# A two-layer network on 8 cores: low-rank weights made during the blocks, another order of the set-up, every word with its own place, softplus corrections on GpSimd

## The chip, the cores and the metric

The kernel runs as one program on all 8 cores of one Trainium2 chip. Each core has TensorE (PE), VectorE (DVE), ScalarE (ACT), GpSimd (POOL) and SyncE (SP), which issues almost all DMAs. The metric is the device time in microseconds of the slowest core for one execution. Of one execution there is a profile, taken on core 1, the slowest there.

## The reference

The input is 2 batches of 2048 tokens, 256 wide; only the parts that the change touches are quoted.

```python
xn = _layernorm(x);  s = _L0_attn_ref(xn, ...);  g = _silu(_L0_ffn_ref(xn, ...));  x = x + s * g     # layer 0
xn = _layernorm(x);  s = _L1_attn_ref(xn, ...);  g = _silu(_L1_ffn_ref(xn, ...));  x = x + s * g     # layer 1
# in _L0_attn_ref, a state-space scan over the tokens:
xc = _silu(conv4(x @ in_proj) + conv_b);  dt, Bm, Cm = split(xc @ x_proj_w)
dt = softplus(dt @ dt_proj_w + dt_proj_b)
h = exp(dt * A) * h + dt * Bm * x_t;   y = sum(h * Cm)
# in _L1_ffn_ref, six linear layers with quantized weights and a low-rank part:
w = (q / 7.5 - 1) * repeat(scale, 16);   out = x @ w.T + bias + (x @ la.T) @ lb.T
```

## The kernel before

Each core owns 256 of the 2048 tokens of each batch. Its scan needs the state that all earlier tokens leave, so each core first runs through up to 1792 earlier tokens of both batches (masked by the row `real`, which is 0 where there is none) and makes from them only the state. This is done in 8 **blocks** of 448 tokens (k = 0 to 7, four for each batch). Then come the core's **own tokens**, two chunks of 128 tokens of both batches, with the whole of both layers. So the program has three stages: the **set-up** (weights are loaded, three are quantized, the first block is prepared), the blocks, and the own tokens, whose first operations already stand between the steps of block 7.

**A block** is 32 steps (16 states n, two halves h of the 512 inner channels). In a step ACT makes two decays `pdecay` = exp(A * `plater`) (L879), into three buffers in PSUM; the product `pwb` = `pdrive` * row n of B comes from POOL (L788, a row spread over the partitions by a DMA, `pbrow`) or, for 4 of the 16 states (`wide_of(k)`), from DVE (L1010, the row spread by a matmul of PE, L721); and DVE multiplies decay and product and sums over the tokens (L1019, two to a step, each with an accumulator read). `pwb` has 8 buffers, so POOL can be up to 8 steps ahead of DVE; ACT can be 3 decays ahead.

**The front of the next block** is done meanwhile, as named words, g = 0 to 3 being a group of 128 channels: `xhat` (normalize, POOL L770, for block 1 in the set-up ACT L800), `xT` (transpose, PE), `u` (ACT L821), `real` (mask, POOL L779), `half`g (input projection, PE L902), `xi`g (copy, ACT L814), `conv`g (PE L909, 4 matmuls), `xc`g (silu, ACT L838, with a table load before and behind the four), `xp` (PE L916, DVE L978), `dt`g (PE L919, then ACT abs L848), `relu`g (DVE L986), `exp`g, `one`g, `ln`g, `cor`g (ACT L856, L860, L864, L868), `sum`g (PE L928, four matmuls that add the four parts of the softplus), `later`g (DVE L995 and L996, a running sum) and `w`g (DVE L1001, which writes `pdrive` for the next block). The correction `cor`g replaces 1 + e by 1 - (1 + e) = -e, with e = exp(-|z|). `stats` (DVE L938) and `small` (POOL L758) are the means and variances, done for several blocks at once.

**The order.** Every engine runs its instructions in the order in which they were written. For the blocks a word has a place, counted in steps; `placed` sorts words and steps by it. The places are one list for each engine (`BEFORE_ACT` and so on) with a shift for each block (`LATE_TOKENS`, `LATE_CONV`, `LATE_CHAIN`), the silus at `SILU_AT[k]`. A DVE product stands right before the step that uses it. PE has no steps of its own there: its words are only sorted. In the own tokens the order is a text for each engine (`PE_TAIL` and so on); what stands between its first bars goes into the steps of block 7.

**The low-rank weights** `w_l` are made in the set-up: ACT turns the whole numbers into q/7.5 - 1 (L2249, three layers at a time), POOL multiplies by the scales (L2193), PE makes la.T @ lb.T (L2300) and DVE adds it (L2409, six times). ACT, PE and SP wait for the last of these before the blocks or what follows them.

Of the kernel before, what the change touches and what calls it, by code (L numbers as in the profile page):

```python
# [182 lines left out]
LATE_CONV = {2: 8.5, 3: 7, 4: 5, 5: 3, 6: 1}
LATE_CHAIN = {1: 10, 2: 7, 3: 5, 4: 3, 5: 1}
# [2321 lines left out]
```

## Time and profile before

| | us |
|---|---|
| median of 3 runs | 856.85 (856.13 to 864.53) |
| the profiled execution | 854.75 |
| its span on core 1, from first to last instruction | 852.9 |
| spans of the 8 cores | 847.4 to 852.9 |
| busy: DVE, PE, ACT, POOL | 697.4 (82%), 627.7 (74%), 616.4 (72%), 588.4 (69%) |
| DMA | 50.03 MB, 59 GB/s on the average |

The span leaves 1.9 us of the execution's own time outside. Busy time is an average over three stages: the set-up ends and the first step begins at 83 us, block 7 ends at 600 us, and the own tokens take the rest. Overlapping instructions of one engine (DVE's L1019 above all) are counted once in the tables by stretch.

### The profile page before, as it was taken

The numbers are of one execution on the slowest core, as the hardware profiler recorded it, in microseconds if no ns is written. First come the engines' busy times: TensorE is split into PE (matmuls) and PEld (weight loads), VectorE is DVE, ScalarE is ACT, GpSimd is POOL, SyncE is SP. The second block draws the span as 40 slices with busy tenths as digits, with TensorE's granted clock in tenths as the row PEclk, the third lists the DMA queues.
The fourth block names the chain that finished last, engine by engine and source line by source line (L and its number), as shares of the span: only waits on it lengthen the run. The fifth ranks groups of instructions, "written<-read, shape, count | busy, mean of one in ns | idle before, by whom it ended". The sixth has DMA issues, their size and how long they took to land. (4 is left out here: it accounts for less than half of the span.)

```text
span 852.9 us, 8836 instructions; the slowest of 8 cores (847.4 to 852.9 us)
## 1 busy us (share of the span) xinstructions
PE 627.7 (74%) x1903; PEld 341.5 (40%) x1903; DVE 697.4 (82%) x1656; ACT 616.4 (72%) x1194; POOL 588.4 (69%) x427
## 2 busy tenths in 40 slices
PE   2799968878788789769769762261656687588997
PEld 1455423334233334224224221120544565467765
DVE  4979988889787888887888899889899989868145
ACT  3284896897896997895996997877756866366335
POOL 2443996995994986786886887986855966473122
PEclk9988969969968969978979777575778599879999
DMA  7711454363211122221111111110111111201000
GB/s 168 198 58 33 90 143 72 44 203 55 55 55 45 54 45 58 41 47 38 47 45 42 46 56 56 43 43 27 56 56 38 51 50 38 62 25 38 1 0 25
DMA packets 42905, 50.03 MB, mean 59 GB/s; under 512 B 10391, under 2 KB 37459, under 8 KB 42852
## 3 DMA queue, kind: packets, MB, share of 16 engines
q1 hardware_dynamic: 41250, 49.44, 22.1%
q10 hardware_dynamic: 1602, 0.02, 0.1%
q8 instruction: 16, 0.26, 0.1%
q14 instruction: 37, 0.30, 0.1%
HBM read 48.63 MB, written 0.82 MB: 58 GB/s over the span
## 5 line engine op out<-in xcount | busy, mean ns | idle before, releaser
L788 POOL TENSOR_TENSOR pwb<-pdrive,pbrow 128x896 f32<-128x896 f32 x192 | 395.5, 2088 | 98.1 <-DVE pwb L1019 56.0
L879 ACT ACTIVATE y_ps<-plater,aneg 128x448 f32<-128x448 f32 x342 | 207.0, 624 | 65.6 <-DVE pwb L1019 59.9
L1019 DVE SCALAR_TENSOR_TENSOR pwb<-y_ps,pwb 128x448 f32<-128x448 f32 x342 | 203.2, 619 | 36.6 <-ACT y_ps L879 33.3
L879 ACT ACTIVATE unit<-plater,aneg 128x448 f32<-128x448 f32 x170 | 106.0, 624 | 21.8 <-DVE pwb L1019 21.8
L1019 DVE SCALAR_TENSOR_TENSOR pwb<-unit,pwb 128x448 f32<-128x448 f32 x170 | 105.3, 620 | 20.1 <-ACT unit L879 18.7
L1628 POOL TENSOR_TENSOR drive<-wx,rows 128x1024 f32<-128x1024 f32 x32 | 75.4, 2356 | 37.8 <-DVE unit L1861 28.5
L1861 DVE TENSOR_TENSOR_SCAN unit<-unit,drive 128x512 f32<-128x512 f32 x64 | 76.1, 1217 | 10.7 <-ACT unit L1355 7.2
L909 PE MATMUL bank<-pxi,pdiag 128*128 128x448 f32 x192 | 79.9, 562 | 0.0
L721 PE MATMUL unit<-pxp,ident 16*128 16x448 f32 x64 | 38.0, 677 | 53.1 <-DVE pwb L1010 53.1
L1010 DVE TENSOR_TENSOR pwb<-pdrive,unit 128x896 f32<-128x896 f32 x64 | 66.5, 1080 | 0.0
L902 PE MATMUL bank<-pu,w_in 128*128 128x452 f32 x96 | 48.7, 641 | 19.0 <-DVE pdrive L1001 15.0
L1107 PE MATMUL y_ps<-ident,hc 128*128 128x128 f32 x256 | 41.1, 317 | 22.1 <-DVE hc L1869 22.1
L1355 ACT ACTIVATE unit<-dt,aneg 128x256 f32<-128x256 f32 x128 | 55.0, 470 | 1.9 <-DVE carry L2450 1.1
L909 PEld LDWEIGHTS bank<-pxi,pdiag 128*128 128x128 f32 x192 | 37.9, 199 | 40.5 <-issue 40.1
L928 PE MATMUL bank<-psoft,ident 128*128 128x448 f32 x96 | 49.3, 599 | 0.0
L1107 PEld LDWEIGHTS y_ps<-ident,hc 128*128 128x128 f32 x256 | 35.0, 164 | 29.5 <-DVE hc L1869 26.4
L1869 DVE TENSOR_TENSOR hc<-unit,rows 128x512 f32<-128x512 f32 x64 | 42.0, 680 | 0.7
L721 PEld LDWEIGHTS unit<-pxp,ident 16*128 16x128 f32 x64 | 10.8, 209 | 77.9 <-issue 76.9
L928 PE MATMUL bank<-pdrive,ident 128*128 128x448 f32 x48 | 28.2, 675 | 12.0 <-ACT psoft L864 12.0
L902 PEld LDWEIGHTS bank<-pu,w_in 128*128 128x128 f32 x96 | 19.9, 217 | 42.7 <-DVE pdrive L1001 18.7
L919 PE MATMUL bank<-pxp,w_dt 16*128 16x448 f32 x48 | 29.0, 726 | 10.7 <-DVE pxp L978 10.4
L1362 ACT ACTIVATE carry<-unit 128x4 f32<-128x4 f32 x61 | 9.8, 168 | 35.6 <-DVE hc L1869 35.4
(376 smaller groups left out, 1309.7 us busy)
## 6 DMA issues: line engine op xcount, KB each, us to landing
pbrow<-before_rows SPq DMA_DIRECT2D x96, 224.0 KB, 3.3
rows<-rows_scratch SPq DMA_DIRECT2D x32, 256.0 KB, 3.3
px<-in_before_dram SPq DMA_DIRECT2D x13, 448.0 KB
w_f<-in_L_attn_ffn_w_dram SPq DMA_DIRECT2D x2, 1024.0 KB
w_l<-in_L_ffn_qweights_dram SPq DMA_DIRECT2D x1, 1536.0 KB, 10.8
lora_scale<-in_L_ffn_scales_dram SPq DMA_DIRECT2D x2, 768.0 KB, 13.5
w_in<-in_L_attn_in_proj_w_dram SPq DMA_DIRECT2D x2, 512.0 KB, 6.8
w_qkv<-attn_in_proj_weight_dram SPq DMA_DIRECT2D x1, 768.0 KB
```

The costliest lines, as they stand in the source:

```text
L721: nc.tensor.matmul(pwide[:, 0:BLK], ident[0:NS, n:n + 1].to_broadcast([NS, P]), pxp[k % 2][0:NS, :], start=True, stop=True).then_inc(b_pe, 1)
L788: nc.gpsimd.tensor_tensor(dst, w, row, ALU.mult).then_inc(b_wb_pool, 1)
L879: nc.scalar.activation(pdecay[q % NDEC][:, 0:BLK], plater[k % 2][:, g, 0:BLK], ACT.Exp, scale=aneg[:, g, n:n + 1]).then_inc(b_decay, 1)
L902: last = t.matmul(pbank[f"conv{g}", k][:, 0:BLKX], w_in[:, j, g * P:(g + 1) * P], pu[:, j, :], start=(j == 0), stop=(j == KD - 1))
L909: last = t.matmul(pbank[name, k][:, 0:BLK], pdiag[:, g, tap, :], pxi[:, g, NTAP - 1 - tap:NTAP - 1 - tap + BLK], start=(tap == 0), stop=(t ...
L928: last = t.matmul(pbank[f"dt{g}", k][:, 0:BLK], one[:, :], part, start=(n == 0), stop=(n == 3))
L1010: v.tensor_tensor(*wb_operands(both), ALU.mult).then_inc(b_wb_dve, 1)
L1019: v.scalar_tensor_tensor(pwb[s % NWB][:, j, :], pdecay[(2 * s + j) % NDEC][:, 0:BLK], 1.0, pwb[s % NWB][:, j, :], ALU.mult, ALU.mult, accu ...
L1107: last = t.matmul(y_ps[j][:, g * P:(g + 1) * P], hc[n % NPROD][:, g * B + j, :], ident[:, :], start=False, stop=(n == NS - 1), is_transpos ...
L1355: last = a_.activation(u[:, k * TOK:(k + 1) * TOK], dt[p][:, g, :], ACT.Exp, scale=aneg[:, g, n:n + 1])
L1628: g_.tensor_tensor(drive[n % 2][:, :, :].rearrange("p (g b) t -> p g b t", b=B), wx[p][:, :, :].rearrange("p g (b t) -> p g b t", b=B), ro ...
L1861: v.tensor_tensor_scan(u[:, :], u[:, :], d, 0.0, ALU.mult, ALU.add).then_inc(S["scan_done"], 1)
```

## The change

It has six parts.

1. **Tables.** Every word gets a place of its own for every block (`ACT_AT`, `PE_AT`, `DVE_AT`, `POOL_AT`, `WIDE`, `WIDE_AT`), and DVE's products are words too (`PROD_AT`).
2. **Corrections.** `cor`g of blocks 1 to 7 becomes a `tensor_scalar` on POOL (128x448); block 0's stay on ACT.
3. **Low-rank weights.** `dequant`i (ACT) and `scaled`i (POOL), one layer at a time, stand between the steps of blocks 0 to 5; `fold`i stands in block 7: PE adds the weight itself (by the identity) and la.T @ lb.T in PSUM, and ACT copies the sum back. DVE has no part in it.
4. **Buffers and loads.** The scales now lie in `w_qkv` and `w_f1` and the low-rank factors in `w_f2`, so these three weights are loaded only in the own tokens (`late0` to `late2`, 2.8 MB), behind `fold5`.
5. **Set-up.** `real` is loaded by SP, not by ACT, and PE waits for it alone; ACT makes `pdiag` after `u`, not first; `w_in` is loaded behind the first quantized weight; the first four turned weights are copied later.
6. **Waits.** The waits for the last low-rank weight (`add5`) go, except one on PE before the own tokens.

```diff
-BEFORE_ACT = [("u", -25), ("xi0", -14.5), ("near", -12), ...
-              ("exp1", 11), ("cor0", 11), ("one1", 12), ...
-LATE_CONV = {2: 8.5, 3: 7, 4: 5, 5: 3, 6: 1}
+PE_AT = {
+    "conv0": (-12, -3.3, -4.8, -6.8, -8.8, -8.8, -7.8),
...
+    "sum2": (26.8, 26, 24, 22, 20, 19, 18),
...
+POOL_AT = {
...
+    "cor0": (25.6, 23, 21, 19, 17, 16, 16),
...
+            if name[:3] == "cor":
+                g = int(name[3])
+                pool.wait_ge(*marked(f"ln{g}", k))
+                nc.gpsimd.tensor_scalar(pcor[:, g, :], pcor[:, g, :], -1.0, 1.0, ALU.mult, ALU.add).then_inc(b_pool, 1)
+                return
+            if name == "scaled":
+                wl = w_l[:, k, :, :].rearrange("p k o -> p (k o)")
+                pool.wait_ge(*copied(f"dequant{k}"))
+                pool.wait_ge(lora_in, LORA_IN)
+                nc.gpsimd.tensor_tensor(wl, wl, lora_scale[k // 3][:, k % 3 * KD * D:(k % 3 + 1) * KD * D], ALU.mult)\
...
+            if name[:4] == "fold":
+                i = int(name[4:])
...
+                t.matmul(unit[2][:, :], ident[:, :], w_l[:, i, :, :].rearrange("p k o -> p (k o)"), start=True, stop=False,
+                         skip_group_check=True)
+                for k in range(KD):
+                    last = t.matmul(unit[2][:, k * D:(k + 1) * D], la_raw[r, i % 3, k * P:(k + 1) * P], lb_raw[r, i % 3, :],
+                                    start=False, stop=True, skip_group_check=True)
...
+                a_.activation(w_l[:, i, :, :].rearrange("p k o -> p (k o)"), unit[2][:, :], ACT.Copy).then_inc(w_out_done, 1)
...
-        SET_UP_ACT = [("diag", 0), *((f"xhat{t}", 0) for t in range(NTILE)), ("u", 0), ("near", 0),
-                      *((f"xi{g}", 0) for g in ALL), *((f"xc{g}", 0) for g in ALL),
+        SET_UP_ACT = [*((f"xhat{t}", 0) for t in range(NTILE)), ("u", 0), ("diag", 0),
+                      ("xi0", 0), ("xi1", 0), ("near", 0), ("xi2", 0), ("xi3", 0), *((f"xc{g}", 0) for g in ALL),
...
-                pe.wait_ge(first_in, 16 * len(load_first))
+                pe.wait_ge(front_in, 16 * len(load_front))
...
-                lora_scaled(0)
-                lora_scaled(1)
...
-                act.wait_ge(w_out_done, out_of("add5"))
...
-                for i in range(NLIN):
-                    fold_added(i)
```

**ACT at the start of the set-up.** `pdiag` is `diag`, `preal` the spread `real`, `pu` is `u`, `pxi` is `xi`.

Before:

```order
L2235 DMA plater<-in_real_dram 1x1796
L2235 DMA cw<-in_L_attn_conv_w_dram 128x4x4
L2235 DMA g1c<-in_L_attn_ln_g_dram 128x2x1
L2235 DMA b1c<-in_L_attn_ln_b_dram 128x2x1
L2235 DMA cb<-in_L_attn_conv_b_dram 128x4x1
L2236 ACT_TABLE_LOAD
L807 ACTIVATE pdiag<-ident,cw 128x128 x16
L2241 ACTIVATE preal<-unit 128x512
L2241 ACTIVATE preal<-y_ps 128x512 x2
L2241 ACTIVATE preal<-unit 128x260
L800 ACTIVATE px<-px,psm 113x256 x4
L821 ACTIVATE pu<-unit,b1c,g1c 128x452
```

Now:

```order
L2354 DMA g1c<-in_L_attn_ln_g_dram 128x2x1
L2354 DMA b1c<-in_L_attn_ln_b_dram 128x2x1
L2354 DMA cw<-in_L_attn_conv_w_dram 128x4x4
L2354 DMA cb<-in_L_attn_conv_b_dram 128x4x1
L2355 ACT_TABLE_LOAD
L2360 ACTIVATE preal<-unit 128x512
L2360 ACTIVATE preal<-y_ps 128x512 x2
L2360 ACTIVATE preal<-unit 128x260
L895 ACTIVATE px<-px,psm 113x256 x4
L918 ACTIVATE pu<-unit,b1c,g1c 128x452
L918 ACTIVATE pu<-bank,b1c,g1c 128x452
L902 ACTIVATE pdiag<-ident,cw 128x128 x16
```

The 16 `pdiag` move from the first place to behind `u`, and the load of `real` goes to SP.

**PE in block 2**, with the front of block 3 (`sum1` to `sum3`) and of block 4 (`half0`, `half1`, `conv0`). Rows with `pdrive1` begin a `sum`.

Before:

```order
L928 MATMUL bank2<-pdrive1,ident 128x448
...
L928 MATMUL bank2<-psoft,ident 128x448
L902 MATMUL bank1<-pu,w_in 128x452 x2
L902 MATMUL bank2<-pu,w_in 128x452 x2
L909 MATMUL bank1<-pxi,pdiag 128x448 x4
L928 MATMUL unit2<-pdrive1,ident 128x448
...
L721 MATMUL unit1<-pxp,ident 128x448
L928 MATMUL bank0<-pdrive1,ident 128x448
```

Now:

```order
L1023 MATMUL bank2<-pdrive1,ident 128x448
...
L1023 MATMUL bank2<-psoft,ident 128x448
L997 MATMUL bank1<-pu,w_in 128x452 x2
L997 MATMUL bank2<-pu,w_in 128x452 x2
L1023 MATMUL unit2<-pdrive1,ident 128x448
...
L799 MATMUL unit1<-pxp,ident 128x448
L1023 MATMUL bank0<-pdrive1,ident 128x448
...
L1004 MATMUL bank1<-pxi,pdiag 128x448 x4
```

`conv0` (the four with `pdiag`) moves from ahead of `sum2` to behind `sum3`. The same holds in blocks 0, 1, 3, 4 and 5.

**POOL at the end of block 0.** The rows with `psoft` are the corrections of block 1 (`cor1`, `cor2`, `cor3`), the rows with `psm` are `small`.

Before:

```order
L788 TENSOR_TENSOR pwb<-pdrive,pbrow 128x896 x3
L758 TENSOR_TENSOR psm<-pmv,epsc 113x20
L758 TENSOR_TENSOR psm<-psm,mhalf 113x20
...
L758 TENSOR_TENSOR psm<-psm 113x20
L788 TENSOR_TENSOR pwb<-pdrive,pbrow 128x896 x3
```

Now:

```order
L845 TENSOR_SCALAR psoft<-psoft 128x448
L836 TENSOR_TENSOR psm<-pmv,epsc 113x20
L836 TENSOR_TENSOR psm<-psm,mhalf 113x20
...
L836 TENSOR_TENSOR psm<-psm 113x20
L878 TENSOR_TENSOR pwb<-pdrive,pbrow 128x896
L845 TENSOR_SCALAR psoft<-psoft 128x448
L878 TENSOR_TENSOR pwb<-pdrive,pbrow 128x896
L851 TENSOR_TENSOR w_l<-w_l,w_qkv 128x512
L845 TENSOR_SCALAR psoft<-psoft 128x448
L878 TENSOR_TENSOR pwb<-pdrive,pbrow 128x896 x6
```

Two of the corrections and the first `scaled` now stand behind `small`, ahead of the products of block 1.

## Rows read from the trace of the kernel before

**Rows 1.** Busy us (instructions) of each engine by stretch, clock, DMA share, GB/s.

```profile
0.00:83.00 83.00, 61.44 (x189) 32.81 (x190) 65.33 (x88) 38.82 (x84) 30.68 (x42) 0.94 0.45 114
83.00:154.00 71.00, 61.53 (x144) 27.00 (x144) 62.09 (x188) 56.81 (x102) 61.96 (x44) 0.87 0.44 95
154.00:600.00 446.00, 309.64 (x686) 132.66 (x684) 378.58 (x1082) 372.28 (x669) 363.20 (x210) 0.80 0.21 55
600.00:852.00 252.00, 195.12 (x887) 149.01 (x887) 191.37 (x301) 148.51 (x341) 132.57 (x134) 0.87 0.12 37
```

**Rows 2.** Waits of DVE from 83 to 600 us: total, times, longest.

```profile
DVE pwb L1019 <- ACT y_ps L879: 33.3, 27, 3.0
DVE pwb L1019 <- ACT unit L879: 18.7, 22, 2.9
DVE plater L995 <- PE bank L928: 11.6, 8, 3.9
DVE pwb L1019 <- POOL pwb L788: 4.0, 5, 1.3
DVE plater L995 <- PE unit L928: 3.4, 2, 3.2
DVE plater L996 <- issue: 2.9, 2, 2.5
```

**Rows 3.** Timeline of the set-up: start, duration, engine, and idle before.

```profile
14.26 4.79 ACT L807 ACTIVATE pdiag<-ident,cw 128x128 f32<-128x128 f32 x16 [9.70 <-DMA cb<-in_L_attn_conv_b_dram]
14.52 2.28 DVE L2359 TENSOR_REDUCE small<-gate_raw 88x128 f32<-88x2048 f32 x1 [7.02 <-DMA gate_raw<-in_L_ffn_w_gate_dram]
24.94 0.73 ACT L821 ACTIVATE pu<-unit,b1c,g1c 128x452 f32<-128x452 f32 x1 [1.92 <-PE bank L895]
...
41.06 1.22 DVE L2386 TENSOR_SCALAR mark<-mark 88x2048 f32<-88x2048 f32 x1
...
53.18 0.62 DVE L978 TENSOR_TENSOR pxp<-bank,preal 48x448 f32<-48x448 f32 x1 [2.40 <-PE bank L916]
...
56.73 7.49 POOL L2193 TENSOR_TENSOR w_l<-w_l,lora_scale 128x1536 f32<-128x1536 f32 x2
...
60.94 4.02 DVE L2386 TENSOR_SCALAR mark<-mark 128x1408 f32<-128x1408 f32 x1
...
78.61 0.68 DVE L2409 TENSOR_TENSOR w_l<-w_l,y_ps 128x512 f32<-128x512 f32 x1
...
83.44 0.62 DVE L1019 SCALAR_TENSOR_TENSOR pwb<-y_ps,pwb 128x448 f32<-128x448 f32 x1 [0.86 <-POOL pwb L788]
```

**Rows 4.** DMA issues of the page: KB each, median us to landing.

```profile
w_f<-in_L_attn_ffn_w_dram SPq DMA_DIRECT2D x2, 1024.0 KB
...
w_in<-in_L_attn_in_proj_w_dram SPq DMA_DIRECT2D x2, 512.0 KB, 6.8
```

**Rows 5.** Groups of ACT and POOL from 83 to 600 us: busy, mean ns, idle before.

```profile
L868 ACT ACTIVATE psoft<-psoft 128x448 f32<-128x448 f32 x28 | 15.8, 564 | 0.0
L788 POOL TENSOR_TENSOR pwb<-pdrive,pbrow 128x896 f32<-128x896 f32 x190 | 391.4, 2088 | 85.1 <-DVE pwb L1019 56.0 <-DVE pdrive L1001 24.6 <-DVE plater L995 3.2
L770 POOL TENSOR_SCALAR px<-px,psm 113x256 f32<-113x256 f32 x24 | 13.2, 554 | 0.0
```

**Rows 6.** Timeline of POOL in block 0.

```profile
116.54 6.15 POOL L788 TENSOR_TENSOR pwb<-pdrive,pbrow 128x896 f32<-128x896 f32 x3
122.66 0.21 POOL L758 TENSOR_TENSOR psm<-pmv,epsc 113x20 f32<-113x20 f32 x1
...
132.21 2.10 POOL L788 TENSOR_TENSOR pwb<-pdrive,pbrow 128x896 f32<-128x896 f32 x1
```

**Rows 7.** Timeline of block 2, between `cor2` and `later2` of block 3.

```profile
262.73 4.30 PE L909 MATMUL bank<-pxi,pdiag 128*128 128x448 f32 x8
263.11 0.56 ACT L864 ACTIVATE psoft<-psoft 128x448 f32<-128x448 f32 x1
266.87 0.92 PE L928 MATMUL unit<-pdrive,ident 128*128 128x448 f32 x2
270.07 0.15 DVE L995 COPY plater<-plater 128x1 f32<-128x1 f32 x1 [3.19 <-PE unit L928]
```

More of the change, by code:

```diff
@@ L194 @@
-SILU_AT = {1: 12, 2: 8, 3: 6, 4: 4, 5: 2, 6: 2, 7: 2}
+ROWS_AT = {1: NS - 2}
+ACT_AT = {
+    "u": (-25, -15, -16, -20, -22, -24, -25),
+    "xi0": (-1, -6, -7.5, -9.5, -11.5, -11.5, -14.5),
+    "near": (-12, -3.5, -5, -6.5, -9, -9, -12),
[23 rows of a table added]
+    "set": (29.3, 31, 29, 27, 25, 24, 23),
+}
+PE_AT = {
[18 rows of a table added]
+}
+DVE_AT = {
[13 rows of a table added]
+    "low": (30.9, 33, 31, 30, 27, 26, 25),
+}
+POOL_AT = {
[4 rows of a table added]
+    "real": (-13, -4.5, -7, -9, -11, -11, -14),
[4 rows of a table added]
+}
+WIDE = (
+    (3, 6, 10, 14),
+    (0, 4, 8, 13),
+    (3, 7, 12, 15),
+    (2, 5, 10, 14),
+    (1, 4, 10, 14),
+    (1, 4, 9, 13),
+    (1, 5, 9, 13),
+    (2, 6, 9, 13),
+)
@@ new lines @@
+WIDE_AT = (
+    (-15, -7.5, 14, 22),
+    (-3.4, 2, 12, 20),
+    (1, 8, 18, 24),
+    (-2, 4, 13, 22),
+    (-4, 2, 14, 22),
+    (-4, 2, 12, 20.75),
+    (-4, 4, 12, 18),
+    (-2, 6, 8, 20),
+)
+PROD_AT = (
[8 rows of a table added]
+)
+ONCE_AT = (
+    (20.75, 44, 84, 84, 116, 116),
+    (31.75, 54, 95, 127, 159, 162),
+    (2, 7, 13, 19),
+    (29,),
+)
+ACT_ONCE = [(at, ("dequant", i)) for i, at in enumerate(ONCE_AT[0])]
+POOL_ONCE = [(at, ("scaled", i)) for i, at in enumerate(ONCE_AT[1])] + [(ONCE_AT[3][0], ("small", 2))]
@@ L196, in there @@
+DVE_ONCE = [(at, ("stats", 4 + i)) for i, at in enumerate(ONCE_AT[2])]
 def there(chunk):
@@ L611, in program @@
                 ("pe", b_pe, 0, SET_UP_PE + pe_steps),
-                ("act", b_act, 0, SET_UP_ACT + placed(BEFORE_ACT, (), SET_UP_ACT)),
-                ("dve", b_dve, 0, SET_UP_DVE + placed(BEFORE_DVE, DVE_ONCE)),
-                ("pool", b_pool, 0, SET_UP_POOL + placed(BEFORE_POOL, POOL_ONCE, SET_UP_POOL + TOKENS))):
+                ("act", b_act, 0, SET_UP_ACT + placed(ACT_AT, ACT_ONCE, SET_UP_ACT)),
+                ("dve", b_dve, 0, SET_UP_DVE + placed(DVE_AT, DVE_ONCE + PRODUCTS)),
+                ("pool", b_pool, 0, SET_UP_POOL + placed(POOL_AT, POOL_ONCE, SET_UP_POOL + TOKENS))):
             for name, k in order:
-                if name not in ("step", "near", "set", "low"):
+                if name not in ("step", "near", "set", "low", "product", "dequant", "scaled"):
                     first_ += MARKS.get(name, 1)
@@ L1006, in dve_state @@
             k, n, h = s // NSTEP, s % NSTEP // NPAIR, s % NPAIR
-            if on_dve(s) and h == 0:
-                for both in range(s, s + NPAIR):
-                    wait_wb(dve, both)
-                    v.tensor_tensor(*wb_operands(both), ALU.mult).then_inc(b_wb_dve, 1)
             if on_dve(s):
@@ L2111, in program @@
                   *(f"fold{n}" for n in range(NLIN)))
-        COPIED = ("real0", "real1", "real2", "real3", "dequant0", "dequant1")
+        COPIED = ("real0", "real1", "real2", "real3", *(f"dequant{i}" for i in range(NLIN)))
         def turn_bank(what):
@@ L2162, in _ @@
                     loads(load_gate[:1], gate_in)
+                    loads(load_w_in, first_in)
                     loads(load_gate[1:], small_in)
```

175 lines of the change are left out of this document (75 added, 100 removed), and 71 rows, old and new, of tables (ACT_AT, BEFORE_ACT, DVE_AT, PE_AT).

## The prediction, made before the run

> **What bounds the kernel now.** I read first the table by stretch [rows 1]: set-up 83 us, block 0 71 us, blocks 1 to 7 446 us, own tokens 252 us. The set-up and the blocks are what the change touches, 600 of 853 us. In the blocks no engine is full, and three are close: DVE, ACT and POOL are busy 378.6, 372.3 and 363.2 of 446 us. So the blocks are bound by DVE together with what it waits for, and the reader is to look next at its waits from 83 to 600 us [rows 2]: 52.0 us for decays of ACT (33.3 + 18.7), 17.9 us for the sums of PE (11.6 + 3.4, and 2.9 that the view calls "issue": it ends behind a sum as well), 4.0 us for products of POOL. POOL itself sat idle for 85.1 us ahead of its products, nearly all of it because DVE had not freed a buffer or had not written the next `pdrive` [rows 5]: it has room. ACT in turn waited for DVE to free decays, so it has room on the average and none at single places: its lead is 3 decays, about 1.7 us. The longest of the waits for ACT, 2.9 and 3.0 us, are the silus with their two table loads, which the change leaves where they were within half a step.
>
> Last I read the set-up as a timeline [rows 3]. DVE has work almost without a gap from 14.52 us, when the first quantized weight has landed, to the last low-rank sum, which begins at 78.61 us with five more behind it, up to the first step at 83.44 us. DVE's list is what ends the set-up, so only what shortens or starts that list counts there.
>
> **Set-up: -13 us.** The terms are on DVE. (a) The first quantized weight is loaded ahead of `w_in`. `w_in` had landed 6.8 us after its issue [rows 4], at about 8.8 us, and the weight at 14.52 [rows 3], 5.7 us later: the gain lies between 0 and 5.7, I take 4, as `w_in` is the smaller of the two. (b) DVE waited 2.40 us for PE's `xp` [rows 3]. ACT no longer waits until 14.26 us for its last small load before it can copy the spread row, and the 4.79 us of `pdiag` come behind `u`, where PE needs some 8 us for the halves anyway; `u`, at 24.94 before, is about 8 us earlier, more than (a), so the wait goes: 2.4. (c) `relu0` and `relu1` no longer wait for the copies ahead of ACT's `dt`: 1.5 by estimate, given back at `relu3`, behind which the copies now stand (2 us). (d) The `mark` of 128x1408 took 4.02 us, while POOL was multiplying by the scales for 7.49 us; the like one of 88x2048 took 1.22 [rows 3], which by columns is 0.84. POOL has nothing there now: 3.2. (e) The six low-rank sums, from 78.61 to 0.86 us ahead of 83.44, are gone: 4.0. Together 4 + 2.4 - 0.5 + 3.2 + 4.0 = 13.1. The first step would begin at 70 to 71 us, between 69 (all of a) and 75 (none of it).
>
> The Trainium skill (SBUF — State Buffer, the section on the two separate sides) says that VectorE and GpSimd share one pair of ports, locked for a whole instruction. That agrees with (d) and would have the whole excess of the 4.02 us go with the neighbour; the sum stays as it is.
>
> **Block 0: about 0.** POOL loses its lead. Before, it had begun its products 6 us ahead of DVE, which was still adding; now both begin within a few us, and POOL's chain decides: up to `cor3` it makes 24 products, `small`, four `xhat`, `scaled0` and four corrections. A product is 6.15 / 3 = 2.05 us, `small` took from 122.66 to 132.21 = 9.6 [rows 6], `xhat` 0.55 [rows 5], `scaled` a sixth of 7.49 = 1.25 [rows 3]. For a correction the nearest row is `xhat`, the same operation on 256 columns: 0.55 us is the floor, 0.55 x 448 / 256 = 0.97 the ceiling; I take 0.82, nearer to the ceiling since columns are most of it. 49.2 + 9.6 + 2.2 + 1.3 + 3.3 = 65.6 us, and a little for `real`. Then come `sum3` (3 us, [rows 7]), `later3`, `w3` and the last three steps, some 5 us. Begun at 66 to 70 us that ends block 0 at about 141 to 142 us, 71 us after the first step, as before. Range -3 to +4.
>
> **Blocks 1 to 7, PE: -12 us.** In block 2 `ln2` of ACT was ready at 263.7 us, but PE had `conv0` in hand from 262.73 to 266.87, then did `sum2`, and DVE waited 3.19 us for it [rows 7]. `conv0` now stands behind `sum3` in blocks 0 to 5. Waits of this kind are the 17.9 us of [rows 2], 3 of them in block 0; of the remaining 15, I take 12 as gone. Range 5 to 15. What is late next is the correction on POOL, priced below. `conv0` itself is not needed before the silus of the next block, most of a block later, so its delay costs nothing.
>
> **Blocks 1 to 7, ACT: -6 us.** 28 corrections leave ACT: 15.8 us busy [rows 5], some 13 us of its pitch. Six `dequant` come (0.5 us each by the 564 ns of the correction, [rows 5]) and six copies of `fold` in block 7, 3 us each: net 7. Without the silus, the waits for ACT are 52 - 7 x 2.9 = 32 us. Each is the price of two or three softplus words in a row, but DVE reaches only part of them; I take 6 us, between 0 and 13.
>
> **Blocks 1 to 7, POOL: +3 us.** 28 corrections x 0.82 = 23 us, bounded by 15 and 27, and six `scaled`, 7.5 us: 30 us against an idle time of 85.1 [rows 5], of which the shorter blocks eat another 18. It stays positive, so POOL doesn't become the bound. But a correction now stands behind a product of 2.05 us on POOL's queue and `sum`g, `later`g and `w`g wait for it. I take 2 to 3 us in all, with a range of 0 to 12.
>
> The Trainium skill (GPSIMD Engine Reference, key points) speaks against this part: for elementwise work VectorE is about twice as fast as GpSimd. The trace agrees as far as it goes, with 554 ns for 256 columns on POOL beside 564 ns for 448 on ACT [rows 5]. Its section on elementwise cycles gives 1.03 cycles per element with one input, an estimate of 0.38 us for the body of a correction at 1.2 GHz; by that the 28 cost some 11 us of POOL instead of 23, and the forecast moves by less than 2 us.
>
> **Own tokens: +2 us.** The six `fold` take PE perhaps 10 us of block 7, where it is mostly idle, and ACT 3 us: +1. The three late loads are 2.8 MB on the queue of the rows of B and C (their sizes: [rows 4]). Rows are asked for about four states ahead, so 5 us more for one of them is mostly covered: +1, range 0 to 8. Nothing else there changes.
>
> **The sum.** -13 + 0 - 12 - 6 + 3 + 2 = -26 us. Against the profiled execution, 854.75 us (span 852.9 and 1.9 outside), that is 828.8. The median of the runs is 856.85, 2.1 above that execution, of which I add nothing, since their lowest is 856.13 and a new order has its own spread: **829 us**, with 821 to 838 as this case's own range.
>
> **Rivals.** *The blocks gain more* (0.17). The waits for ACT shrink by all the 13 us that it is relieved of, the PE waits by all 15, and the late loads are hidden: -13 - 15 - 13 + 0 + 1 = -40, so 815 us. For it: all places are free now, so the products of DVE can cover other waits too. Against it: the silus' waits are untouched.
>
> *POOL eats the gain of the blocks* (0.20). If POOL's idle time is not where it is needed, its work of 24 x 2.05 + 3.3 + 2.2 + 1.3 + 0.4 = 56.4 us for a block, plus `sum3` and `w3` (4.7 us) and the wait for the next `pdrive`, sets blocks of 62 to 63 us, near the 63.7 of now (446 / 7). Then only the set-up stays: 854.75 - 13 + 1 = 843 us, 838 to 848. For it: three engines within 4% of each other. Against it: 85 us of idle time on POOL.
>
> *No change within 1%* (0.06): in addition half of the set-up's gain is lost, since the loads and not DVE's list decide: about 853.
>
> *Slower: corrections late for the sums* (0.06). On ACT a correction cost 0.47 us of pitch; on POOL it can wait for a product, 2.05, and take 0.82: 2.4 us later. Where PE and DVE already stand waiting, all of it is seen: 28 x 2.4 = 67 us, so 829 + 67 - 3 = 893. It becomes slower than now once each correction costs DVE 1 us on the average (26 / 28). Against it: POOL is up to 8 steps ahead, and its corrections stand about 6 steps behind their `ln`g in the count of steps, so both should be reached at about the same time; for it: block 0, where POOL has no lead and `cor2` and `cor3` stand behind `small`.
>
> **How the numbers follow.** The forecast has a chance of 0.51, the rivals 0.17, 0.20, 0.06 and 0.06. The range reaches from 814 to 846: it takes in the middle of both neighbours and leaves out the outer half of the first, the two last, and little more. A run of this kernel can tell 1% (8.6 us) from no change. Faster by more than that means under 848.3: 0.88. Same: 0.06. Slower: 0.06.
>
> **What would show it.** The first step of DVE (the scalar_tensor_tensor of `pwb`) at 70 to 71 us, with the `mark` of 128x1408 at about 0.9 us and no low-rank sum ahead. Block 0 ending about 12 us earlier than 154, the last one about 27 earlier than 600. DVE's waits behind the sums under 6 us in all, those for ACT at 44 to 48, for POOL at 5 to 10. A correction on POOL of 0.8 to 1.0 us. The own tokens within 3 us of 252. I would be wrong if DVE waited for sums as long as before with POOL's correction, not PE's `conv0`, as the last to come; if POOL's idle time fell under 20 us; or if the first weight landed no earlier.

## The result and the profile after

The changed kernel takes 835.5 us, the median of 4 runs (833.66 to 846.2), against 860.69 (856.13 to 865.09) before: ratio 0.970, interval 0.963 to 0.977. The forecast was 829 us, with 814 to 846 as its range.

In some executions of every one of these kernels two or more cores show a lower granted clock in the own tokens and are some 10 us longer there; executions without such cores took 853.6 to 857.8 us before (14 of them, median 855.7) and 833.7 to 838.3 changed (6, median 835.4), so some 20 of the 25 us between the two medians above are the change's own, a ratio of 0.976.

In the profiled execution, of 846.2 us, cores 0 and 1 took 268 us for the own tokens and the others 253 to 257, so the profile after is read on core 7, with a span of 835.3 us. The table by stretch answers to [rows 1]; the columns are the same.

```profile
0.00:81.00 81.00, 63.39 (x176) 32.36 (x177) 58.17 (x82) 37.82 (x85) 20.24 (x40) 0.92 0.45 117
81.00:152.60 71.60, 55.52 (x127) 23.84 (x126) 61.63 (x187) 54.58 (x96) 66.54 (x47) 0.83 0.32 86
152.60:578.70 426.10, 317.26 (x727) 139.48 (x725) 377.22 (x1083) 368.79 (x656) 382.10 (x241) 0.82 0.22 52
578.70:835.30 256.60, 193.34 (x887) 148.46 (x887) 193.50 (x301) 148.64 (x341) 132.81 (x134) 0.87 0.16 48
```

The set-up is only 2 us shorter, block 0 is 1 us longer, blocks 1 to 7 take 426 us instead of 446, and in them POOL is now the busiest engine (382 us, DVE 377).

One core says little of a few us, since the loads land at other times on each. The next table therefore has means over the 8 cores, worked out from each core's timeline: when POOL's first product starts, when DVE's first step starts (b0), when block 0 ends, and how long blocks 1 to 7 take. Each row is a kernel of this study; the names are those of the experiments below.

| mean of 8 cores, us | POOL's first product | b0 | end of block 0 | blocks 1 to 7 | end of block 7 |
|---|---|---|---|---|---|
| before | 76.3 | 82.2 | 152.2 | 444.6 | 596.7 |
| changed | 75.3 | 79.9 | 151.2 | 426.1 | 577.3 |
| changed, again | 75.3 | 79.8 | 151.2 | 426.0 | 577.3 |
| b_no_adds | 76.5 | 79.3 | 152.5 | 444.2 | 596.7 |
| b_conv_late | 77.0 | 82.9 | 151.2 | 435.8 | 587.0 |
| b_two | 77.0 | 83.0 | 157.7 | 437.6 | 595.3 |
| a_cor_act | 74.4 | 78.9 | 149.0 | 436.3 | 585.3 |
| a_no_lora | 74.7 | 79.3 | 150.2 | 424.1 | 574.3 |
| a_w_in_first | 77.2 | 81.7 | 152.9 | 425.6 | 578.5 |
| a_xi_late | 75.3 | 77.5 | 151.0 | 426.0 | 577.0 |
| a_turns_early | 72.7 | 77.3 | 148.6 | 426.3 | 575.0 |
| a_small_late | 74.8 | 79.3 | 149.7 | 435.3 | 585.0 |
| a_start | 70.0 | 73.9 | 147.1 | 425.1 | 572.3 |
| a_start_small | 69.3 | 73.3 | 146.4 | 425.9 | 572.3 |

The two profiles of the changed kernel agree within 0.1 us in all columns. The waits of DVE from 81 to 578.7 us (in total, times, longest) answer to [rows 2]:

```profile
DVE pwb L1112 <- ACT y_ps L974: 35.0, 27, 4.9
DVE plater L1092 <- PE bank L1023: 9.8, 8, 3.7
DVE pwb L1112 <- ACT unit L974: 8.3, 10, 2.9
DVE pwb L1112 <- POOL pwb L878: 8.3, 8, 1.4
```

The waits for ACT fell from 52.0 to 43.3 us, of which 4.9 are a single one ahead of the first step, which was not there before; those behind sums fell from 17.9 to 9.8, of which 5.2 are in block 0; those for POOL rose from 4.0 to 8.3. In blocks 1 to 7 PE now stands 22.0 us ahead of its sums until POOL has made a correction, but DVE waits only 4.6 us behind sums there. Next come the groups of POOL and ACT in the same stretch (busy, mean ns, idle before), which answer to [rows 5]:

```profile
L878 POOL TENSOR_TENSOR pwb<-pdrive,pbrow 128x896 f32<-128x896 f32 x190 | 392.2, 2094 | 37.3 <-DVE pwb L1112 21.0 <-DVE pdrive L1098 15.8 <-DVE plater L1092 0.4
L845 POOL TENSOR_SCALAR psoft<-psoft 128x448 f32<-128x448 f32 x28 | 16.0, 571 | 5.1 <-ACT psoft L963 5.0
L860 POOL TENSOR_SCALAR px<-px,psm 113x256 f32<-113x256 f32 x24 | 13.3, 567 | 0.0
```

POOL's idle time ahead of its products fell from 85.1 to 37.3 us. A correction takes 571 ns there. The timeline of the set-up, in order of time, answers to [rows 3]:

```profile
13.40 2.28 DVE L2455 TENSOR_REDUCE small<-gate_raw 88x128 f32<-88x2048 f32 x1 [5.14 <-DMA gate_raw<-in_L_ffn_w_gate_dram]
49.59 0.61 DVE L1077 TENSOR_TENSOR pxp<-bank,preal 48x448 f32<-48x448 f32 x1
55.89 0.89 DVE L2482 TENSOR_SCALAR mark<-mark 128x1408 f32<-128x1408 f32 x1
60.71 0.68 DVE L1083 TENSOR_SCALAR pdrive<-bank,dtb 128x448 f32<-128x448 f32 x1 [2.35 <-ACT psoft L945]
74.50 1.08 DVE L1093 TENSOR_TENSOR_SCAN plater<-pones,bank 128x448 f32<-128x448 f32 x1 [2.08 <-issue]
75.51 0.38 PE L2415 MATMUL y_ps<-ident,down_raw 128*64 128x128 f32 x2
76.04 0.39 ACT L2349 ACTIVATE w_d<-y_ps 64x256 f32<-64x256 f32 x1
76.51 8.21 POOL L878 TENSOR_TENSOR pwb<-pdrive,pbrow 128x896 f32<-128x896 f32 x4 [27.84 <-ACT w_d L2349]
79.82 0.55 ACT L909 ACTIVATE pxi<-unit 128x452 f32<-128x452 f32 x1 [0.83 <-PE unit L997]
80.27 1.19 ACT L974 ACTIVATE y_ps<-plater,aneg 128x448 f32<-128x448 f32 x2
81.04 0.62 DVE L1112 SCALAR_TENSOR_TENSOR pwb<-y_ps,pwb 128x448 f32<-128x448 f32 x1 [4.94 <-ACT y_ps L974]
```

The `mark` is as short as forecast and no low-rank sum is left, yet DVE stands 4.9 us ahead of its first step. Another list ends the set-up: PE's sums, then the turned pieces of `w_d` behind them, their copies on ACT (up to 76.4), and only then POOL's first product, since the raw weights lie where the products go. It was so in the kernel before too, on core 1 (the last copy of `w_d` on ACT, then POOL's first product):

```profile
76.69 0.39 ACT L2230 ACTIVATE w_d<-y_ps 64x256 f32<-64x256 f32 x1
77.16 6.17 POOL L788 TENSOR_TENSOR pwb<-pdrive,pbrow 128x896 f32<-128x896 f32 x3 [12.95 <-DVE plater L992]
```

In the changed kernel DVE's first step waits for a decay that stands behind the copies `xi0` and `xi1`. At the end of block 0 (POOL and DVE) the rows answer to [rows 6]:

```profile
129.95 3.55 POOL L836 TENSOR_TENSOR psm<-psm,mhalf 113x20 f32<-113x20 f32 x1
134.68 2.08 POOL L878 TENSOR_TENSOR pwb<-pdrive,pbrow 128x896 f32<-128x896 f32 x1
136.74 0.56 POOL L845 TENSOR_SCALAR psoft<-psoft 128x448 f32<-128x448 f32 x1
142.70 0.15 DVE L1092 COPY plater<-plater 128x1 f32<-128x1 f32 x1 [3.68 <-PE bank L1023]
```

`cor2` comes behind `small` and a product, and DVE waits 3.7 us for its sum. In block 2 (PE and DVE; they answer to [rows 7]) `conv0` now stands behind all sums, and `later2` doesn't wait:

```profile
262.11 0.91 PE L1023 MATMUL unit<-psoft,ident 128*128 128x448 f32 x2
264.44 0.15 DVE L1092 COPY plater<-plater 128x1 f32<-128x1 f32 x1
267.01 3.17 PE L1004 MATMUL bank<-pxi,pdiag 128*128 128x448 f32 x8
```

### The profile page after: what moved, and what is told of

It reads as the page before. It is cut to its first block and busy times, and to the rows that moved or that the text cites. A ratio compares the mean times of both kernels' runs of the same rounds, so it can differ in the third digit from the quotient of the medians.

```text
span 844.4 us, 8861 instructions; the slowest of 8 cores (828.9 to 844.4 us)
## 1 busy us (share of the span) xinstructions
PE 645.1 (76%) x1915; PEld 354.7 (42%) x1915; DVE 691.6 (82%) x1650; ACT 608.8 (72%) x1176; POOL 601.5 (71%) x459
## 3 DMA queue, kind: packets, MB, share of 16 engines
q1 hardware_dynamic: 41252, 49.45, 28.5%
## 5 line engine op out<-in xcount | busy, mean ns | idle before, releaser
L1004 PE MATMUL bank<-pxi,pdiag 128*128 128x448 f32 x192 | 75.6, 541 | 0.5 <-DVE pst L1033 0.5
L1199 PE MATMUL y_ps<-ident,hc 128*128 128x128 f32 x256 | 43.1, 329 | 22.9 <-DVE hc L1987 22.9
L997 PE MATMUL bank<-pu,w_in 128*128 128x452 f32 x96 | 45.2, 601 | 13.4 <-DVE pdrive L1098 10.8
L799 PE MATMUL unit<-pxp,ident 16*128 16x448 f32 x64 | 35.5, 637 | 23.2 <-DVE pwb L1057 23.2
L1014 PE MATMUL bank<-pxp,w_dt 16*128 16x448 f32 x48 | 34.3, 856 | 24.5 <-DVE pxp L1077 16.3
L1004 PEld LDWEIGHTS bank<-pxi,pdiag 128*128 128x128 f32 x192 | 35.9, 189 | 37.9 <-issue 35.9
L1199 PEld LDWEIGHTS y_ps<-ident,hc 128*128 128x128 f32 x256 | 37.0, 170 | 30.2 <-DVE hc L1987 26.6
L1023 PE MATMUL bank<-pdrive,ident 128*128 128x448 f32 x48 | 30.2, 719 | 16.3 <-POOL psoft L845 16.3
L1023 PEld LDWEIGHTS bank<-psoft,ident 128*128 128x128 f32 x96 | 21.8, 227 | 23.8 <-issue 23.8
## 6 DMA issues: line engine op xcount, KB each, us to landing
w_f<-in_L_ffn_scales_dram SPq DMA_DIRECT2D x1, 768.0 KB, 13.1
```

The costliest lines, as they stand in the source:

```text
L997: last = t.matmul(pbank[f"conv{g}", k][:, 0:BLKX], w_in[:, j, g * P:(g + 1) * P], pu[:, j, :], start=(j == 0), stop=(j == KD - 1))
L1004: last = t.matmul(pbank[name, k][:, 0:BLK], pdiag[:, g, tap, :], pxi[:, g, NTAP - 1 - tap:NTAP - 1 - tap + BLK], start=(tap == 0), stop=(t ...
L1023: last = t.matmul(pbank[f"dt{g}", k][:, 0:BLK], one[:, :], part, start=(n == 0), stop=(n == 3))
L1199: last = t.matmul(y_ps[j][:, g * P:(g + 1) * P], hc[n % NPROD][:, g * B + j, :], ident[:, :], start=False, stop=(n == NS - 1), is_transpos ...
```

## The experiments

Eleven edited kernels ran, and the changed kernel once more; names that begin with b_ are edits of the kernel before, those with a_ of the changed one. A few us are read from the table of stretches above and not from the time.

**b_conv_late**: `conv0` alone.

```diff
 PLACED_AT = {..., ("xi3", 1): 4.5,
+             ("conv0", 2): -3.3, ("conv0", 3): -4.8, ("conv0", 4): -6.8, ("conv0", 5): -8.8, ("conv0", 6): -8.8,
+             ("conv0", 7): -7.8}
```

> The kernel before, with one edit: conv0 of blocks 2 to 7 takes the places of the changed kernel on PE, behind sum3 of the block before it. By the prediction's PE term, the waits of DVE behind the sums (14.8 us in blocks 1 to 7) shrink by 12 and nothing else gets late: ratio 0.986, about 845 us where before has 857. After the traces of before and after (14.8 against 4.6 us) I expect 10 of them here, ratio 0.988. Rival: the sums then wait for ACT's ln and cor instead, since in this kernel ACT still makes the corrections; then the waits move to ACT and the ratio stays over 0.995.

Measured: 844.76 us where before had 855.95, ratio 0.9875 (0.9805 to 0.9946). Blocks 1 to 7 are 8.8 us shorter, and block 7 ends 9.7 us earlier. The waits of DVE in blocks 1 to 7 (core 3):

```profile
DVE pwb L1021 <- ACT y_ps L881: 39.3, 27, 3.0
DVE pwb L1021 <- ACT unit L881: 17.2, 20, 2.9
DVE pwb L1021 <- POOL pwb L790: 1.6, 2, 0.9
DVE plater L997 <- PE bank L930: 1.1, 2, 0.9
```

The waits behind sums went from 14.8 us to 1.3 (with 0.2 that the view calls "issue"), and the waits for ACT grew from 47.9 to 56.5: of 13.5 us a part came back as waits for decays. ACT itself now stands 9.7 us at its `xi` copies until PE has made the halves, against 0.8 before. The term holds in direction, with 8.8 us in place of 12.

**a_cor_act**: the corrections back on ACT, all else as changed.

```diff
 ACT_AT = {
+    "cor0": (20.41, 18.01, 17.01, 14.26, 12.01, 11.01, 11.01),   # and cor1 to cor3 behind exp2, exp3, ln3
 POOL_AT = {
-    "cor0": (25.6, 23, 21, 19, 17, 16, 16),
```

> The changed kernel with the corrections of blocks 1 to 7 back on ACT, each right behind exp of the next group, everything else in its new place. If the move to POOL is what took 11.6 us from DVE's waits for ACT, they come back in large part (+7 to +11) and the waits for POOL (4.3 us more than before) and the late sum2 of block 0 (3.7) go: +2 to +6 us net, ratio to before 0.973 to 0.977. Rival: the new places alone did it; then this kernel is 0 to 5 us faster than the changed one, since POOL's chain in block 0 is 2.3 us shorter and no correction waits for a product: ratio 0.964 to 0.970.

Measured: 846.0 us, ratio 0.989 (0.982 to 0.996), where the changed kernel has 0.970. Blocks 1 to 7 are 10.2 us longer, block 0 is 1.3 us shorter (70.1 against 71.4). Neither theory had so much. With the corrections on ACT and the new places DVE waits, in blocks 1 to 7 on core 0:

```profile
DVE pwb L1112 <- ACT y_ps L974: 32.2, 28, 2.9
DVE plater L1092 <- PE bank L1023: 10.2, 7, 3.1
DVE pwb L1112 <- ACT unit L974: 10.1, 11, 2.9
DVE pwb L1112 <- POOL pwb L878: 4.7, 5, 1.4
```

42.3 us for ACT and 13.1 behind sums (10.2, 0.3, and 2.6 that end in "issue"), against 36.3 and 4.6 in the changed kernel: more than half of the loss is in sums that wait for ACT's chain of softplus words, not in decays. PE stands 28.5 us ahead of its sums for ACT's corrections there, against 22.0 us for POOL's in the changed kernel. The corrections stood at one set of places on ACT; others were not tried.

**b_two**: the kernel before with these two edits and nothing else.

```diff
 PLACED_AT = {...              # conv0 as in b_conv_late
-BEFORE_ACT = [..., ("cor0", 11), ... ("cor1", 14), ... ("cor2", 17), ... ("cor3", 19), ...
+BEFORE_POOL = [..., ("cor0", 16), ("cor1", 19.75), ("cor2", 22), ("cor3", 24)]
```

> The kernel before with two edits only: conv0 behind sum3 as in b_conv_late, and the corrections of blocks 1 to 7 on POOL, about 5 steps behind their old places on ACT. The set-up, the low-rank weights and all other places stay. Theory: these two edits are nearly the whole gain. The first was worth 11 us (855.95 to 844.8), the second 10.5 (846.0 against 835.5 with it undone), so 834 to 837 us on a chip where before has 856 to 857: ratio 0.975 to 0.978, with blocks 1 to 7 at 426 to 430 us. Rival: the move to POOL pays only together with places of their own for every word; then it gives 0 to 5 us here: ratio 0.982 or more.

Measured: 853.86 us, ratio 0.9916 (0.987 to 0.996), and block 7 ends only 1.4 us earlier than before: the rival was right. The move by itself even costs time. Against b_conv_late the corrections on POOL cost 6.4 us in block 0 and 1.8 in the later ones. Block 0 on core 1 (DVE, then PE, then POOL):

```profile
143.30 0.15 DVE L1003 COPY plater<-plater 128x1 f32<-128x1 f32 x1 [8.08 <-PE bank L936]
```
```profile
137.31 1.86 PE L936 MATMUL bank<-pdrive,ident 128*128 128x448 f32 x2 [3.29 <-POOL psoft L779]
```
```profile
129.91 3.55 POOL L761 TENSOR_TENSOR psm<-psm,mhalf 113x20 f32<-113x20 f32 x1
136.69 1.09 POOL L779 TENSOR_SCALAR psoft<-psoft 128x448 f32<-128x448 f32 x2
```

Two corrections stand behind `small`, and one sum is 8.1 us late. This is the mechanism of the prediction's slower rival, at one place. In blocks 1 to 7 of the same core the relief of ACT buys nothing in all:

```profile
DVE pwb L1027 <- ACT y_ps L887: 36.5, 22, 3.0
DVE pwb L1027 <- ACT unit L887: 16.3, 21, 2.9
...
ACT pxi L822 <- PE bank L910: 11.1, 7, 1.9
ACT pxi L822 <- PE unit L910: 4.1, 3, 1.8
...
POOL psoft L779 <- ACT psoft L876: 23.6, 14, 3.1
```

DVE's waits for ACT are 52.8 us, 3.7 less than in b_conv_late, but those behind sums are 5.6 us (3.8, and 1.8 that end in "issue") instead of 1.3. ACT gets ahead and then stands 15.2 us at its `xi` copies, which wait for PE's halves (9.7 of it already in b_conv_late); POOL stands 23.6 us waiting for `ln`. In the changed kernel, with halves, copies and corrections at places of their own, ACT stands 1.6 us at `xi` (core 7), POOL 5.0 for `ln`, and DVE waits 36.3 us for ACT. So behind `conv0` neither the move to POOL nor the other new places give anything by themselves: blocks 1 to 7 take 444.6 us before, 435.8 with `conv0` alone, 437.6 with the move as well, 436.3 with all places and no move, and 426.1 with all of it. The new places include those of DVE's products and which four states DVE makes them for; which of the places matter beside the move was not tried apart, nor were other places for the corrections in b_two.

**b_no_adds**: the kernel before with the low-rank products and sums cut down.

```diff
 # the six sums of DVE; the products of PE likewise
-                    v.tensor_tensor(wl, wl, turn_bank(f"fold{i}")[:, :], ALU.add)
+                    v.tensor_tensor(wl[:, 0:4], wl[:, 0:4], turn_bank(f"fold{i}")[:, 0:4], ALU.add)
```

> The kernel before with the six low-rank products of PE and the six sums of DVE cut down to 4 columns each (it leaves the low-rank part of layer 1 out; all waits stay). The prediction's term (e) says 4.0 us of set-up: first step at 79.3 instead of 83.4, and the whole program 4 us faster, ratio 0.995. The theory drawn from the traces: POOL can't begin its products before the last turned weight is copied (77 us in the kernel before) and block 0 then belongs to POOL's chain, so the first step moves by 4 us, but the end of block 0 by at most 1: block 0 grows from 70.5 to 74 us, ratio 0.999.

Measured: ratio 1.0016 (0.9978 to 1.0054). The first step comes 2.9 us earlier, block 0 ends at 152.5 us instead of 152.2, and POOL's first product starts at 76.5 in place of 76.3. On core 1 it is released by the copy of `w_d` and not by DVE:

```profile
76.04 4.12 POOL L788 TENSOR_TENSOR pwb<-pdrive,pbrow 128x896 f32<-128x896 f32 x2 [13.78 <-ACT w_d L2230]
```

The low-rank sums on DVE had cost nothing: the prediction's term (e), 4.0 us, is refuted, and the second theory holds.

**a_xi_late**: the first decays ahead of `xi0` and `xi1`.

```diff
-    "xi0": (-1, -6, ...      "xi1": (0, -3, ...
+    "xi0": (1.5, -6, ...     "xi1": (2.5, -3, ...
```

> The changed kernel with xi0 and xi1 of block 1 at 1.5 and 2.5 steps, as in the kernel before, instead of ahead of the first decays of ACT. In the trace the first step (81.0 us on core 7) waits 4.9 us for its decay, which stands behind these two copies, and they for PE's halves. Theory one, the decay ends the set-up: first step at 78.7, and 2.3 us off the time. Theory two, block 0 belongs to POOL, whose first product begins at 76.5 either way: first step at 78.7, block 0 longer by as much, 0 to 0.5 us off the time.

Measured: first step 2.4 us earlier (77.5), end of block 0 0.2 us earlier. The waits of DVE for POOL in block 0 went from 1.1 us to 6.9 (core 7):

```profile
DVE pwb L1112 <- POOL pwb L878: 6.9, 5, 2.6
```

So block 0 belongs to POOL's chain. The timed ratio, 0.982 (0.977 to 0.987), is higher than the changed kernel's 0.970. The difference isn't in the stretches that the edit touches, as block 7 ends 0.3 us earlier than in the changed kernel; what is left is the own tokens, which the edit leaves as they were and which took 253 to 264 us on the cores of this profile.

**a_turns_early**: where PE turns the weights.

```diff
-                    if name == "sum0":
+                    if (name, k) == ("dt0", 0):
                         turns(0, 4)
-                    if name == "sum3":
+                    if name == "sum0":
                         turns(4, 8)
```

The copies on ACT move likewise.

> The changed kernel with the turned pieces of w_g ahead of dt0 and those of w_u ahead of sum0 on PE and ACT, as near as can be to where they were before. PE has 3.6 us of idle time ahead of dt0, and none from there to the last turned piece at 75.9. If PE's list ends the set-up (sums, then the turned w_d, then its copy, then POOL's first product), all of this moves 2.4 us earlier: POOL's first product at 74.1, the end of block 0 and of the program 2.4 us earlier. If DVE's list ends it, as the prediction had it, nothing moves, since DVE's own work is the same: 0.

Measured, as the first theory had it: POOL's first product 2.6 us earlier, the end of block 7 2.3 us earlier. The timed ratio, 0.977 (0.970 to 0.985), can't tell it from the changed kernel. PE's list ends the set-up, not DVE's.

**a_w_in_first**: `w_in` ahead of the first weight again.

```diff
-                    loads(load_gate[:1], gate_in)
                     loads(load_w_in, first_in)
+                    loads(load_gate[:1], gate_in)
```

> The changed kernel with w_in loaded ahead of the first quantized weight again. The prediction gave this swap 4 us (a). The traces show the weight landing 1.1 us earlier only and w_in taking 12.6 us instead of 6.8, as if both shared the same time. By that theory the first step moves 1 us later or not at all: 0 to +1.1 us. By the prediction's term it would be 4 us later: ratio to before 0.975.

Measured: 839.53 us, ratio 0.9785 (0.970 to 0.987), an interval that overlaps the changed kernel's. On the mean of the cores the first weight's reduction starts at 14.95 us instead of 12.69, and POOL's first product 1.9 us later. The swap is worth about 2 us at the start of block 0, between what the two theories said, and 1.2 us at the end of block 7.

**a_no_lora**: the spread low-rank work cut to 4 columns.

```diff
-                a_.activation(wl, wl.bitcast(I32), ...
+                a_.activation(wl[:, 0:4], wl[:, 0:4].bitcast(I32), ...       # scaled and fold likewise
```

> The changed kernel with dequant, scaled and fold cut down to 4 columns each (it leaves the low-rank part of layer 1 out, its words and waits stay where they are). It prices the work that was moved out of the set-up. The prediction has 3 us of ACT's and 7.5 us of POOL's time for it in the blocks and +1 in block 7: if POOL's chain in block 0 decides (scaled0 stands ahead of cor3), 1.3 us go there, and 1 to 4 us in the later blocks: 2 to 5 us faster, ratio 0.964 to 0.968. Rival: it is hidden everywhere but in block 0, 1 us.

Measured: 834.73 us, ratio 0.9741 (0.969 to 0.979), not to be told from the changed kernel. By the stretches block 7 ends 3.0 us earlier, within the 2 to 5 that were expected: 1.0 us by the end of block 0, 0.9 in block 1, 0.6 in block 2, 0.8 in block 7, where the folds stand, and nothing in the others. So most of this work is hidden, but not all. The own tokens take 254.1 us on the median core, against 254.8 and 255.1 in the two profiles of the changed kernel and 252.8 before: at most 1 us of what they take more is this work's.

**a_small_late**: `small` from step 29 to 40.

```diff
-    (29,),
+    (40,),
```

> The changed kernel with small (9.6 us on POOL) at step 40 instead of 29, so in block 1 and behind the corrections of block 1. In block 0 sum2 and sum3 wait for cor2 and cor3 on POOL, which stand behind small: DVE idles 3.7 and 1.3 us. Theory: both waits go and block 0 takes 67 instead of 71.5 us; in block 1 POOL has to make up 9.6 us with little lead, which gives back 0 to 3: 2 to 5 us faster. Rival: POOL has no lead in block 1 and all comes back there: 0.

Measured: ratio 0.991 (0.988 to 0.995), and block 7 ends 7.7 us later than in the changed kernel. Block 0 gets 1.0 us shorter, block 1 9.5 us longer (68.0 against 58.5). In block 0 (core 7) DVE's waits behind sums fell from 5.2 us to 2.4, and POOL now stands 7.8 us for `w3` of DVE instead of 4.4: with 9.6 us less on POOL, DVE's own list comes just behind. In block 1 POOL has no lead to pay from: its 9.6 us are paid in full. That is worse than the rival.

**a_start, a_start_small and the changed kernel again**: what the runs point to.

```diff
 # both: the edits of a_xi_late and a_turns_early, and
+                    if name == "sum3":
+                        turns(8, N_TURNS)
+COR_ONE = [(f"cor{g}", 1) for g in range(4)]      # on ACT at 20.41, 23.06, 25.21, 26.81
-    (31.75, 54, 95, 127, 159, 162),
+    (34.5, 64.5, 95, 127, 159, 162),              # a_start_small: 64.4, 64.5, and small at 34.5
```

> The changed kernel unchanged, to compare the others with on the same chip: ratio 0.970, between 0.963 and 0.977.

> The changed kernel with what the runs point to: the turned weights early (2.4 us in the stretches of a_turns_early), the turned w_d ahead of sum3 as well (1 us, since POOL's first product can then run while sum3 is made), xi0 and xi1 behind the first decays (0 by itself, since POOL decides block 0), the corrections of block 1 on ACT (1.2 us of block 0 by a_cor_act), scaled0 and scaled1 at places where POOL waits for the next block's w words (0.8 us). If POOL's chain is what ends block 0, these add up to 5 us: block 7 ends at 572 us on the average of the cores instead of 577. If DVE's or ACT's lists end it by then, 2.5 us.

> As a_start, but small (9.6 us on POOL) at step 34.5, where POOL waits 4.4 us (7.8 in a_small_late) for w3 of block 1, instead of 29. Theory: what POOL waits there hides 5 to 8 of the 9.6 us, so block 0 gets 3 to 4 us shorter and block 1 up to 3 longer: 0 to 3 us faster than a_start. Rival: as in a_small_late POOL has no lead in block 1 and every us of small is paid there: block 1 grows by 6 to 9 us and the kernel is 3 to 6 us slower than a_start.

Measured on one chip: the changed kernel 842.97 us (lowest 835.86), ratio 0.9765 (0.966 to 0.987); a_start 832.09 (lowest 830.99), ratio 0.966 (0.958 to 0.975); a_start_small 833.19 (lowest 832.77), ratio 0.968 (0.961 to 0.975). Block 7 of a_start ends 5.0 us earlier than in the changed kernel, 4.1 of it by the end of block 0. That is the sum that was expected, but not by its terms: POOL's first product moved 5.3 us where 3.4 were expected, and block 0 got no shorter from POOL's start on (77.1 us, 75.9 in the changed kernel), though the corrections and `scaled0` had left it. The times have the same sign, though their intervals overlap. POOL's start on core 7:

```profile
69.62 2.09 POOL L880 TENSOR_TENSOR pwb<-pdrive,pbrow 128x896 f32<-128x896 f32 x1 [20.77 <-ACT w_d L2351]
73.73 8.23 POOL L880 TENSOR_TENSOR pwb<-pdrive,pbrow 128x896 f32<-128x896 f32 x4 [2.02 <-DVE pdrive L1100]
```

The first product now runs while `sum3` is made, and the second waits 2.0 us for `w3`. In a_start_small nearly all of `small` is hidden, but block 1 takes 1.0 us more and nothing is won. From POOL's first product to its end block 0 takes 77.1 us here too, with 9.6 us less on POOL: once POOL's chain is shorter, other lists end block 0.

## Why the prediction kept its range and was wrong in the set-up

The time lay in the range and on the side that was forecast. Of the 13 us of set-up, though, only 1 reached the end of block 0, and blocks 1 to 7 gave only 3.5 us more than forecast; the width of the range took this in. That the two medians differ by 25 us, nearly the 26 of the forecast, is luck, since about 20 are the change's own.

- **Set-up, -13 forecast, -2.3 measured** (first step 82.2 to 79.9 us, where the prediction had 70 to 71). The first step thus came behind both bounds of the prediction, 69 and 75. The step that failed is the prediction's "DVE's list is what ends the set-up", with all terms summed on it. Single terms were good: (b) the wait for `xp` is gone; (d) the `mark` took 0.89 us, and the pass ahead of it 0.88 in place of 1.41, so 3.7 us instead of 3.2. (a) was 1.7 us, not 4. (c) was too kind: DVE waits 4.0 us for the `relu` words instead of 1.7. And (e) was 0, as b_no_adds shows: already before, POOL could not start until the turned `w_d` was copied, at 76.3 us. PE's list has no gap from `dt0` to the last turned piece, so what DVE saves beyond it turns into waits (2.1 and 4.9 us). Since block 0 goes by POOL's start, 75.3 against 76.3 us, the reordered set-up is worth 1 us. On (d), the Trainium skill's page "SBUF — State Buffer", section "SBUF: two separate sides", says of the port pair that VectorE and GpSimd share that one instruction holds it for its whole length and blocks the other. The trace agrees: with POOL idle beside it the `mark` took 0.89 us instead of 4.02.
- **Block 0, 0 forecast, +1.4 measured**, within its bounds. POOL's chain decides, as was said; a_xi_late shows it. That the prediction said so of block 0 and still summed the set-up on DVE was its inconsistency: a chain of POOL starts with POOL's first product.
- **PE, -12 forecast.** Waits behind sums in blocks 1 to 7 fell by 10.2 us (to 9.8 in all, where it had said under 6), and `conv0` alone gave 8.8.
- **ACT, -6 forecast.** Waits for decays in blocks 1 to 7 fell by 11.6 us (47.9 to 36.3), though ACT is only 3.5 us less busy (372.3 to 368.8). The term was sized by work taken away. By b_two this is worth nothing with the old places, and by a_cor_act the new places are worth nothing without it; it took both to get fewer waits.
- **POOL, +3 forecast**: +4.3 us of waits. A correction takes 0.57 us, not 0.82; 28 of them 16.0 us, near the lower bound of 15 and not the ceiling of 27. POOL's idle time fell to 37 us, above the 20 at which the prediction would have been wrong, and the slower rival's mechanism appeared at two places of block 0 (3.7 us in the changed kernel, 8.1 in b_two). The estimate from the Trainium skill's page "GPSIMD Engine Reference", section "Elementwise — side-by-side cycle accounting", had 0.38 us for the body of a correction and 11 us for the 28. The trace has 0.57 and 16.0 for the whole instructions, nearer to it than to the prediction's own 23.
- **Blocks 1 to 7 in sum**: -15 forecast, -18.5 measured; block 7 ends 19.4 us earlier (596.7 to 577.3), where the prediction had said about 27. Block 7 itself is 1.0 us longer, as the folds' term of +1 had it.
- **Own tokens, +2 forecast**: on the median core (cores over 260 us left out) 252.8 before and 252.1 to 253.5 in its variants, 254.8 and 255.1 in the two profiles of the changed kernel and 252.6 to 255.1 in its variants. About 2 us, no more than the cores' own spread. The late loads were not tried by themselves.

So the forecast of -26 us was made of -13 and -15 and +2, and what came, by the stretches of the profiled executions, is -1 at the end of block 0, -18.5 and +2, so -17. The timed ratio says 20 to 32 us, and the medians 855.7 and 835.4 of the section on the result say 20. Where the 3 us between 17 and 20 lie stays open.

## What to carry to other kernels

Before a stage's gain is summed on the busiest engine, ask of every other engine what it waits for at the stage's end: here POOL's first product began right behind the last weight copy in the trace before too (77.16 us on core 1, the copy's end 77.08, though the view named a word of DVE as the releaser), and removing work beside it gains nothing. Work moved off an engine pays only if the words behind it can move up too, so a move and its places are one change and are to be priced as one. A long instruction chain on an engine without a lead (`small`, 9.6 us) is paid in full by whatever stands behind it; where the engine waits anyway, as in a_start_small, most of it is hidden.

## What the runs showed of the hardware

- Two loads issued one behind the other on one queue behaved as if they shared the time. With `w_in` (512 KB) first, the weight's 704 KB were there at 14.35 us on the mean of the cores (14.95 in a_w_in_first); with the weight first, at 12.69, and `w_in` took 12.0 us from issue to landing instead of 6.8 [rows 4] (6.9 in a_w_in_first). The swap gives the one some 2 us and takes 5 from the other. On core 1 of the changed kernel:

```profile
w_in<-in_L_attn_in_proj_w_dram SPq DMA_DIRECT2D x2, 512.0 KB, 12.0
```

- A tensor_scalar of POOL with constants took 571 ns for 448 columns, the one with operands from a tile 567 ns for 256 columns: scaling the second by columns, to 0.97 us, overpriced the first by 0.40.
- PE's clock ahead of the sums. In the changed kernel PE is idle for 1.7 us ahead of `xT` of block 1 and for 3.6 us ahead of `dt0`, and busy for only 1.0 of the 6 us from 44 to 50. From 50 to 62 us the granted clock is 0.50, the level of 1.2 GHz, and a pair of 448-column matmuls takes 1.70 us, against 0.92 later. Before, on core 1, with the turned pieces of `w_g` ahead of `xp`, PE was busy for all of 44 to 50 us, and the clock from 50 to 62 was 0.78. The stretches of the changed kernel on core 7, and two pairs of matmuls in them:

```profile
44.00:50.00 6.00, 1.04 (x9) 0.79 (x8) 5.96 (x4) 3.02 (x6) 0.36 (x2) 0.94 0.27 79
50.00:62.00 12.00, 11.66 (x28) 6.31 (x29) 7.87 (x12) 9.46 (x21) 0.00 (x0) 0.50 0.09 24
62.00:76.00 14.00, 13.89 (x57) 7.86 (x55) 11.85 (x23) 5.15 (x16) 0.00 (x0) 0.96 0.20 65
60.54 1.70 PE L1023 MATMUL bank<-psoft,ident 128*128 128x448 f32 x2
64.02 0.92 PE L1023 MATMUL unit<-pdrive,ident 128*128 128x448 f32 x2
```

How much of PE's late list is the clock's and how much its order's was not tried apart.
